# The code of a way that is not taken is moved behind each engine's last instruction

**Profile.** One profiled execution on the slowest core, in us unless ns is written; L12 is line 12 of the kernel. 1 busy time (PEld: TensorE's weight loads), 2 busy tenths in 40 slices (PEclk: granted clock), 3 DMA queues, 4 the chain that ended last, 5 costly groups with the idle time before them and its releaser, 6 DMA issues.

```text
span 263.7 us, 5787 instructions; the slowest of 8 cores (258.4 to 263.7 us)
## 1 busy us (share of the span) xinstructions
PE 227.2 (86%) x2131; PEld 180.7 (69%) x2131; DVE 196.8 (75%) x617; ACT 161.6 (61%) x434; POOL 105.9 (40%) x106
## 2 busy tenths in 40 slices
PE   0766999979999999999699993799918999999795
PEld 0435687868888887888577862786605888868664
DVE  3369659897888999999987963846994789726903
ACT  3243559869888888888759821489807422553210
POOL 0121219885784749676420005005970250240400
PEclk9996899999999999999989999599986999999957
DMA  7999552027201532122000004000000000000000
GB/s 148 261 240 286 173 61 82 0 82 199 60 25 30 167 104 66 42 62 61 2 4 0 4 1 127 4 1 0 2 1 0 0 0 4 0 2 0 2 0 20
DMA packets 7875, 15.33 MB, mean 58 GB/s; under 512 B 1440, under 2 KB 4768, under 8 KB 7840
## 3 DMA queue, kind: packets, MB, share of 16 engines
q1 hardware_dynamic: 7840, 14.89, 21.0%
HBM read 14.75 MB, written 0.13 MB: 56 GB/s over the span
## 4 chain that ended last, share of the span: by engine, by line
PE 56%; DVE 21%; ACT 8%; issue 7%; DMA 3%; POOL 3%; SPq 1%; POOLq 0%; DVEq 0%
PE psT L1554 9%; PE psOK L1493 8%; PE psOK L1501 7%; DVE arena L1293 5%; PE psOK L1568 5%; PE psS L1538 4%; PE psS L1751 4%; DMA arena<-wk 3%; PE psOK L1589 2%; DVE stat L935 2%; PE psT L1751 2%; PE psOK L1576 2%; PE psT L1470 1%; DVE arena L947 1%; ACT arena L733 1%
## 5 line engine op out<-in xcount | busy, mean ns | idle before, releaser
L733 ACT ACTIVATE arena<-arena 128x256 f32<-128x256 f32 x112 | 55.5, 501 | 0.7 <-DVE arena L1043 0.7
L1043 DVE CUSTOM_DVE_ANT_0 arena<-psS,arena 128x256 f32<-128x256 f32 x128 | 46.5, 419 | 3.8 <-issue 3.8
L531 POOL TENSOR_TENSOR cl<-arena,ch 128x1024 fp32r<-128x1024 f32 x8 | 20.8, 2602 | 41.4 <-DVE ch L989 41.4
L741 ACT COPY arena<-psT 128x512 f32<-128x512 f32 x64 | 33.8, 579 | 2.8 <-PE psT L1554 2.8
L1554 PE MATMUL psT<-cst,arena 128*128 128x128 f32 x256 | 34.2, 277 | 0.5 <-ACT arena L741 0.5
L1554 PEld LDWEIGHTS psT<-cst,arena 128*128 128x128 f32 x256 | 30.0, 142 | 3.1 <-ACT arena L741 0.8
L581 POOL TENSOR_TENSOR arena<-arena,cst 128x256 f32<-128x256 f32 x16 | 11.0, 689 | 39.2 <-DVE arena L1049 39.0
L1293 DVE SCALAR_TENSOR_TENSOR arena<-arena,vec 128x1024 f32<-128x1024 f32 x9 | 19.8, 2204 | 5.7 <-ACT arena L824 5.5
L1470 PE MATMUL psT<-cst,arena 128*128 128x128 f32 x32 | 7.1, 388 | 17.7 <-DVE arena L947 17.7
L1501 PE MATMUL psOK<-wvh,ch 128*128 128x256 f32 x64 | 20.0, 312 | 2.1 <-DVE KL L1026 2.1
L733 ACT ACTIVATION_READ_ACCUMULATOR arena<-arena 128x1 f32 x112 | 21.6, 193 | 0.0
(11 more groups left out here) (244 smaller groups left out, 592.0 us busy)
## 6 DMA issues: line engine op xcount, KB each, us to landing
arena<-ctx_tail SPq DMA_DIRECT2D x8, 512.0 KB, 4.1
win_then_head<-mask_head SPq DMA_DIRECT2D x8, 384.0 KB, 3.8
arena<-mask_tail SPq DMA_DIRECT2D x8, 256.0 KB, 6.3
X<-x SPq DMA_DIRECT2D x4, 256.0 KB, 6.7
win_then_head<-winT SPq DMA_DIRECT2D x1, 1024.0 KB, 12.9
arena<-wqkv SPq DMA_DIRECT2D x1, 768.0 KB, 4.5
late_weights<-woutT SPq DMA_DIRECT2D x1, 512.0 KB, 14.4
arena<-wq SPq DMA_DIRECT2D x1, 256.0 KB, 7.0
```

Of the source, the lines that this page charges most:

```text
L531: pool.tensor_tensor(cl[h][:, :, :], ctx_t[h], ch[h][:, :, :].bitcast(F32), ALU.subtract).then_inc(cl_ready, 1)
L733: act.activation(SM[g % 2][:, k, :], SM[g % 2][:, k, :], ACT.Exp, bias=least(g, k), scale=-1.0, accum_out=sums[:, g % 4, k:k + 1]).then_in ...
L741: act.copy(PT[g % 2][:, 2 * h:2 * h + 2].rearrange("p k t q -> p (k t q)"), psT[h][:, :]).then_inc(pt_ready, 1)
L1043: dve.tensor_tensor_reduce(SM[g % 2][:, k, :], ps_s[k][:, TAIL * (g % 2):TAIL * (g % 2) + TAIL], msk_b[s % 2][:, TAIL * j:TAIL * j + TAIL] ...
```

**Starting point.**

| what | value |
|---|---|
| time, median of 3 runs | 263.93 us (263.33 to 265.19) |
| span of the profiled execution, slowest core (core 1) | 263.7 us |
| spans of the 8 cores | 258.4 to 263.7 us |
| TensorE busy | 227.2 us (86%) |
| VectorE busy | 196.8 us (75%) |
| ScalarE busy | 161.6 us (61%) |
| GpSimd busy | 105.9 us (40%) |
| chain that ended last | PE 56%, DVE 21%, ACT 8%, issue 7%, DMA 3%, POOL 3% |
| instruction queues q8 and q14 | 19 and 16 packets, 0.31 and 0.13 MB |

**Reference program.**

```python
x = x + xattn(_layernorm(x), ctx_1024, ctx_1024, mask, wq, bq, wk, bk, wv, bv, wo, bo)
x = x + attn(_layernorm(x), W_in, conv_w, conv_b, W_x, A_log, D, W_out)
x = x + ffn(_layernorm(x), g_info, W_qkv, W_proj, b_proj)

# in xattn: the mask takes keys out of the softmax
scores = jnp.where(mask[:, None, :, :] == 0, NEG, scores)
# the given mask is the same for all 64 rows of a batch, and 0 for a head of at least 768 keys
mask = jnp.where(jnp.broadcast_to(_validS2[:, None, :], (16, 64, 1024)), 0, 1).astype(jnp.int32)
```

**Change tried.** On each of the five engines `with eng.If(flag > 0): general_way()` becomes `with aside(...)` around all that the engine still has to do. `aside` makes two blocks of code: `rest`, with that remainder, laid out right behind the conditional branch, and `general` behind it, which ends in a branch back to `rest`. `rest` ends in a branch to `done`, behind `general`. No operation, wait or buffer is changed; the lines of the remainder are only indented.

```diff
+        @contextmanager
+        def aside(eng, name, wanted, general_way):
+
+            on = [eng.engine]
+            eng.br_cond(wanted, on_true=f"{name}_general", on_false=f"{name}_rest")
+            with nc.body(f"{name}_rest", valid_engines=on):
+                yield
+                eng.br(f"{name}_done")
+            with nc.body(f"{name}_general", valid_engines=on):
+                general_way()
+                eng.br(f"{name}_rest")
+            nc.switch_bb(f"{name}_done")
+
...
-            with sp.If(load_flag(sp) > 0):
-                general_way()
-
-
-            sp.wait_ge(x1_ready, SETS + 1)
...
+            with aside(sp, "sp", load_flag(sp) > 0, general_way):
+
+
+                sp.wait_ge(x1_ready, SETS + 1)
+                sp.dma_start(wqkv_s, wqkv.rearrange("(c p) n -> p c n", p=P)).then_inc(wqkv_in, 16)
+                sp.wait_ge(out_ready, 1)
+                sp.dma_start(out, OUT).then_inc(out_done, 16)
+                sp.wait_ge(out_done, 16)
...
-            with pool.If(load_flag(pool) > 0):
-                general_way()
...
+            with aside(pool, "pool", load_flag(pool) > 0, general_way):
...
-            with act.If(load_flag(act) > 0):
-                general_way()
...
+            with aside(act, "act", load_flag(act) > 0, general_way):
...
+            with aside(dve, "dve", general > 0, general_way):
...
+            with aside(pe, "pe", general > 0, general_way):
```

More of the change, by code:

```diff
@@ L12 @@
-from contextlib import ExitStack
+from contextlib import ExitStack, contextmanager
 import numpy as np
@@ L651, in _ @@
[L651 to L664, removed]
@@ L667, in _ @@
[L667 to L681, removed]
@@ L920, in _, with conv_input, conv_tap, conv_silu @@
-            for k, (rows, pairs) in enumerate(TILES_3):
-                w = pairs.stop - pairs.start
-                act.wait_ge(t3_mm, k + 1)
-                act.copy(PT3[:, pairs, 0:rows], ps_p3[(2, 0, 1)[k]][:, 0:w * rows].rearrange("p (j q) -> p j q", j=w)
-                         ).then_inc(pt3_ready, 1)
+            with aside(act, "act", load_flag(act) > 0, general_way):
+                act.preload_act_table(ACT.Sqrt)
+                act.wait_ge(aggr_step, 2 * NT)
+                act.activation(std[:, :], mv[:, :, 1], ACT.Sqrt, bias=eps_c[:, :]).then_inc(ln_std_ready, NT)
+                for g in range(NT // 2):
+                    ln_evac(1, g)
+                act.wait_ge(bb_mm, 1)
+                act.activation(qgn, bank[3][:, 0:NC], ACT.Sqrt).then_inc(qg_std, 1)
+                act.preload_act_table(ACT.Silu)
+                act.wait_ge(pad_ready, 1)
+                def conv_input(c):
+                    for n in range(2):
+                        act.wait_ge(xc_mm, 2 * c + n + 1)
+                        act.activation(CV[:, c, HALF * n:HALF * n + HALF], xc_bank[2 * c + n], ACT.Identity,
+                                       bias=vec[:, V_CB + c:V_CB + c + 1],
+                                       scale=vec[:, V_CW + TAPS * c + TAPS - 1:V_CW + TAPS * (c + 1)]).then_inc(tap_last, 1)
+                        act.copy(XCP[:, c, 8 * n:8 * n + 8, TAPS - 1:],
+                                 xc_bank[2 * c + n].rearrange("p (b s) -> p b s", b=8)).then_inc(xc_ready, 1)
+                def conv_tap(k):
+                    act.wait_ge(xc_ready, 2 * (CONV_POOL + 1))
+                    act.activation(tap_product(k).rearrange("p (b s) -> p b s", b=B), XCP[:, CONV_POOL, :, k:k + S], ACT.Copy,
+                                   scale=vec[:, V_CW + TAPS * CONV_POOL + k:V_CW + TAPS * CONV_POOL + k + 1]).then_inc(tap_ready, 1)
+                def conv_silu(c):
+                    if c == CONV_POOL:
+                        act.wait_ge(pool_conv_step, TAPS - 1)
+                    else:
+                        act.wait_ge(conv_step, (TAPS - 1) * (CONV_DVE.index(c) + 1))
+                    act.activation(XCS[:, c, :], CV[:, c, :], ACT.Silu).then_inc(xcs_ready, 1)
+                def z_silu(u):
+                    n, c = u // EC, u % EC
+                    act.wait_ge(z_mm, u + 1)
+                    act.activation(Z[:, c, HALF * n:HALF * n + HALF], rot[c], ACT.Silu).then_inc(z_ready, 1)
+                conv_input(0)
+                conv_input(1)
+                conv_tap(0)
+                conv_input(2)
+                conv_silu(CONV_ORDER[0])
+                conv_tap(1)
+                conv_input(3)
+                conv_tap(2)
+                z_silu(0)
+                conv_silu(CONV_ORDER[1])
+                z_silu(1)
+                conv_silu(CONV_ORDER[2])
+                z_silu(2)
+                conv_silu(CONV_ORDER[3])
+                act.preload_act_table_set("natural_log_exp_and_others")
+                act.wait_ge(w2_in, W2_ALL)
+                act.activation(a_exp[:, :], alog[:, :], ACT.Exp).then_inc(aexp_ready, 1)
+                act.wait_ge(dbl_mm, 1)
+                act.activation(t_abs, x_delta, ACT.Abs).then_inc(abs_ready, 1)
+                act.wait_ge(abs_ready, 1)
+                act.activation(t_exp, t_abs, ACT.Exp, scale=-1.0).then_inc(abs_ready, 1)
+                act.wait_ge(abs_ready, 2)
+                act.activation(t_ln, t_exp, ACT.Ln, bias=1.0).then_inc(sp_step, 1)
+                act.wait_ge(delta_ready, 1)
+                act.wait_ge(a_ready, 1)
+                act.activation(dA, delta, ACT.Exp, scale=a_neg[:, :]).then_inc(dA_ready, 1)
+                act.preload_act_table(ACT.Silu)
+                for u in range(EC - 1, 2 * EC):
+                    z_silu(u)
+                act.preload_act_table(ACT.Sqrt)
+                def queries3(n):
+                    for c in range(NC):
+                        u = NC * n + c
+                        act.wait_ge(q3_mm, u + 1)
+                        act.copy(Q3[:, c, HALF * n:HALF * n + HALF], ps_q3[u]).then_inc(q3_ready, 1)
+                        act.activation(SQ[:, c, HALF * n:HALF * n + HALF], ps_q3[u], ACT.Square).then_inc(q3_ready, 1)
+                for t in range(NT - 2):
+                    ln_std(2, t)
+                ln_evac(2, 0)
+                ln_evac(2, 1)
+                ln_std(2, NT - 2)
+                ln_std(2, NT - 1)
+                ln_evac(2, 2)
+                queries3(0)
+                ln_evac(2, 3)
+                act.wait_ge(kv3_mm, 1)
+                act.copy(V3, ps_v3).then_inc(v3_ready, 1)
+                queries3(1)
+                act.wait_ge(sim_mm, 1)
+                act.activation(n2, ps_n2, ACT.Sqrt).then_inc(n2_std, 1)
+                for c in range(NC):
+                    act.wait_ge(st3_mm, c + 1)
+                    act.copy(ST3[:, HC * c:HC * c + HC, :].rearrange("p h q -> p (h q)"), ps_st3[c]).then_inc(st3_ready, 1)
+                for c in range(NC):
+                    act.copy(STR3.rearrange("p (h q) -> p h q", h=H)[:, HC * c:HC * c + HC, :],
+                             ps_st3[c].rearrange("p (h q) -> p h q", h=HC)[:, :, 0:REG]).then_inc(st3_ready, 1)
+                act.preload_act_table(ACT.Exp)
+                for k, (rows, pairs) in enumerate(TILES_3):
+                    if k < 2:
+                        act.wait_ge(sm3_ready, k + 1)
+                    else:
+                        act.wait_ge(least3_off, 1)
+                    act.activation(P3[0:rows, pairs, :, :], SM3[0:rows, pairs, :, :], ACT.Exp, scale=-1.0).then_inc(p3_ready, 1)
+                for k, (rows, pairs) in enumerate(TILES_3):
+                    w = pairs.stop - pairs.start
+                    act.wait_ge(t3_mm, k + 1)
+                    act.copy(PT3[:, pairs, 0:rows], ps_p3[(2, 0, 1)[k]][:, 0:w * rows].rearrange("p (j q) -> p j q", j=w)
+                             ).then_inc(pt3_ready, 1)
@@ L1260, in general_way @@
                 leave_general(dve)
-            with dve.If(general > 0):
-                general_way()
-            dve.wait_ge(ln_std_ready, 2 * NT)
-            dve.reciprocal(rstd[:, :], std[:, :]).then_inc(ln_rstd, NT)
-            for t in range(NT):
-                ln_apply(1, t, XN2)
-            dve.tensor_tensor(qsq, qg, qg, ALU.mult).then_inc(qg_step, 1)
-            for g in range(NT // 2):
-                ln_low(1, g)
-            dve.wait_ge(qg_std, 1)
-            dve.reciprocal(qgn, qgn).then_inc(qg_step, 1)
@@ L1327, in add_mixer @@
-            def add_mixer(t):
-                dve.wait_ge(out2_mm, t + 1)
-                dve.tensor_tensor(X[:, t, :], X1[:, t, :], out_bank[t], ALU.add).then_inc(x2_ready, 1)
-            first, second = range(NT // 2), range(NT // 2, NT)
-            for t in first:
-                add_mixer(t)
-                if t > 0:
-                    dve.wait_ge(x2_ready, t)
-                    ln_stats(2, t - 1)
-                if t > 1:
-                    ln_aggregate(2, t - 2)
-            dve.wait_ge(x2_ready, len(first))
@@ L1367, in _ @@
-            ln_inverse(2, NT - 1)
-            ln_apply(2, NT - 1, XN3)
-            for g in (2, 3):
-                ln_low(2, g)
```

(194 more changed lines are left out.)

590 lines of the change are left out of this document (225 added, 365 removed).

**Effect.** Run time went down by 1.0%.

The changed kernel takes 261.60 us (median of 5 runs), the kernel before, beside it on the same chip, 264.11 us. The ratio is 0.9897, with a 95% interval from 0.9868 to 0.9927: faster by 1.0%. The span of the slowest core went from 263.7 to 259.4 us in the profiled executions, which overstates it: the mean span of the eight cores went from 260.57 to 257.79 us.

What follows compares the result with a forecast made beforehand. VectorE was taken to bound the kernel where the change acts, with 4.96 us of issue on the chain. 263.9 - 4.4 (gap) - 1.2 (clock and transposes) + 1.2 (end branches) = 259.5 us, between 257.5 and 262.8.

Steps and rivals of the forecast that it cites:

- the side that was forecast: Whole kernel: faster by over 1%, chance 0.77; within 1% 0.15, slower by over 1% 0.08.
- the main step: VectorE between the first layer's last variance and L1266's reciprocal: 4.96 us of issue is code fetch; 4.4 us off the chain.
- The term for the clock and the transposes: TensorE's two groups of eight transposes: clock mostly stays full, VectorE's eight normalized tiles pace them; 1.2 us gained.
- the end of the program: Branch ending every engine: four partly hidden behind the last DMA, SyncE's open; costs 1.2 us, between nothing and 2.49.
- The rival: At VectorE's branch: untaken stalls like taken, 4.96 us stay, end branches add 2.5 us, 266.0 us; slower by over 1%: 0.08.

**Why the prediction was right, and where it missed.**

The forecast was 259.5 us with a range of 257.5 to 262.8; measured were 261.6 us, 1.0% below the kernel before. The time is inside the range and on the side that was forecast, and the main step was right. The rest of the sum was not: the forecast gain was 4.4 us, and the mean span fell by 2.78. The term for the clock and the transposes missed by 1.4 us, and 1.0 us was lost in two later stages that the sum had at nothing; the gap gave 0.3 us more and the end of the program took 0.5 us less than forecast, which hid a part. The width of the range covers this, not the sum.

**The main cause of the gain: code fetched across a far jump, while a large load ran. Right, and a little short.** The prediction read VectorE's 4.96 us of issue, between its last variance and the reciprocal, as the fetch of code from behind its branch over the general way, and priced its removal at 4.4 us. The mean gap of the eight cores was 5.23 us, and it fell to 0.50 us: 4.73 us. That the distance of the jump made it, and not the branch itself, is shown by cutting the skipped code to one instruction with all branches left in place: the gap fell to 0.50 us as well, and the kernel took 260.31 us. That the load had a share is shown by delaying the load of wqkv (768 KB) in the kernel before until after the reciprocal: with the jumps untouched the gap fell to 2.87 us, and the kernel took 261.45 us against 264.35, as much of a gain as the whole change. The packet of instructions that VectorE waits for started 3.23 us after the last variance beside the load and 0.97 us after it without. The Trainium skill, in "Runtime: NRT & Kernel Launch", section "Instruction fetch mechanics", says that instructions are prefetched purely in sequence, and that a taken branch whose target is outside the current window stalls until that target has been fetched. The near and the far jump agree, 0.50 against 5.23 us.

**The rival fell.** The strongest way to the other side was that an untaken branch stalls as much as a taken one. The conditional branch, still there and not taken, left 0.50 us between the variance and the reciprocal on every core, and 0.3 us of that is ScalarE's root. (By its own terms, 263.9 + 2.5, this rival came to 266.4 us and not to the 266.0 that it named.)

**The clock and the transposes: wrong sign.** The prediction counted 1.2 us for a clock that stays at full, with the transposes paced by VectorE's tiles. In fact the stage from the reciprocal to the first projection of the second layer went from 4.83 to 4.99 us. The step that failed is the one that took the tiles at their old 2.67 us. They had been that fast because they began at 165.58, when GpSimd had finished writing its constants at 163.5; the five microseconds of waiting had kept the two apart. Starting at 160.15 they run beside GpSimd, and one tile of 128x256 took 1.34 us against a median of 0.41, so the eight took 3.60. Two groups of instructions of the changed kernel, line L958, core 4, and of the same line where GpSimd is held back (durations are least, median and greatest of 24):

```profile
L958 DVE TENSOR_SCALAR arena<-X,mv,rstd x24: 381/406/1337, 5.4 to 223.6; 128x256 f32<-128x256 f32 x24
```

```profile
L959 DVE TENSOR_SCALAR arena<-X,mv,rstd x24: 383/408/413, 6.2 to 222.3; 128x256 f32<-128x256 f32 x24
```

TensorE was idle for 1.33 us ahead of the first transposes and for 0.86 us behind the slow tile, and on five of eight cores its clock fell to half (1.2 GHz) at the transposes after all, for 3.4 us against 6.8 before. The three cores that kept full clock took 4.53 us for the stage, the five 5.09 to 5.61. Holding GpSimd's constants back until the tiles were done, and nothing else, brought the stage to 3.61 us, kept the clock at full (2.4 GHz) there on all eight cores, and the kernel to 259.39 us. Measured against before, 4.83 - 3.61 = 1.22 us: the predicted 1.2 us were there to be had, and an engine beside the path took them. It is GpSimd's copy of 128x1024 that does it, and not the fills around it: on each of the 40 cores of the five kernels in which the two meet, the slow tile is the one that starts 0.03 to 0.04 us after the copy, and on 39 of them it ends 0.33 to 0.34 us after the copy has ended (0.15 on the other); on core 4 of the changed kernel the copy runs from 161.09 to 162.12 and the tile from 161.12 to 162.46. The three tiles ahead of it ran beside fills of 32x128 and took 0.41 us each; no tile but the slow one took more than 0.52 us on any of the 40. The Trainium skill, in "SBUF — State Buffer", section "Who interferes with whom", says that tensor_scalar can run in a mode in which VectorE uses a second pair of ports, that it then contends with GpSimd for that pair, that whichever issues first has it for the whole instruction, and that the other blocks. The slow tile agrees: it waited out the copy instead of sharing with it.

**A late loss at half clock.** This the prediction did not have: it put every stage behind the transposes at nothing. From VectorE's first convolution step to the issue of the output's store the mean of the cores rose by 0.75 us. It comes in two places, each where a stretch of half clock reaches into dense work of TensorE.

The first is in the second layer, where TensorE waits 6.3 us for VectorE's convolution and the clock falls to half around that pause in every kernel. It was at half for 6.8 us there, before and after, but in the kernel before TensorE was busy for 2.8 to 3.8 us of it, in the changed one for 3.2 to 5.8 us. The three cores that kept full clock through the transposes had 5.6 to 5.8 us, and reached ScalarE's table load for the third layer's exponential 0.6 to 0.8 us later than the others; the mean rose by 0.33 us. Windows of core 1 of the changed kernel behind its pause, and its six matmuls of L1760 against the same six of the kernel before, core 1:

```profile
192.00:196.00 4.00, 3.31 (x26) 1.48 (x27) 1.00 (x4) 3.23 (x6) 0.00 (x0) 0.50 0.01 2
196.00:200.00 4.00, 4.00 (x14) 3.24 (x13) 2.36 (x6) 2.54 (x4) 0.00 (x0) 0.70 0.00 0
```

```profile
195.40 2.93 PE L1760 MATMUL psT<-q_low,win_parts 128*128 128x512 f32 x6
```

```profile
201.44 2.15 PE L1751 MATMUL psT<-q_low,win_parts 128*128 128x512 f32 x6
```

The second is in the third layer, and it is the larger: from that table load to the store the mean rose by 0.42 us. On five of the eight cores of the changed kernel TensorE was busy for 9.3 to 10.1 us there while its clock was at half, and they took 22.0 to 22.3 us; on the other three it was busy for 5.8 to 6.7 us at half clock, and they took 20.8 to 21.1 us. In the kernel before, seven cores were of the shorter kind and one of the longer. The 12 us ahead of the store, core 4 of the kernel before (first) and of the changed kernel (second):

```profile
245.00:257.00 12.00, 9.54 (x62) 6.37 (x62) 4.87 (x14) 1.90 (x4) 1.04 (x1) 0.72 0.01 1
```

```profile
244.50:256.50 12.00, 10.46 (x61) 7.29 (x61) 3.85 (x11) 1.17 (x2) 0.96 (x1) 0.57 0.01 3
```

Together this gives 86.7 us on the three cores with both losses, 86.3 us on the two with the second alone, and 84.7 to 85.1 us on the other three, which is what seven of the eight cores took before (84.9 to 85.1). With GpSimd held back, all eight cores had full clock through the transposes, and yet five of them took 84.8 to 85.0 us here and three 86.6 to 86.7. So early full clock does not by itself bring the late loss; what decides it on a core is not settled.

**The far branches at the end: right in kind, too dear.** The prediction put 1.2 us on the branches behind the last instructions. From the issue of the store to the end of the span it took 2.89 us against 2.15: 0.74 us. It took the jumps of the four engines that end before the output lands as partly hidden, and laid the open part on SyncE, whose branch follows the landing. The failed part is VectorE's jump, which is not hidden: its branch comes with its last instruction, just ahead of the store, and it reaches its end only 2.47 us after the store's issue, where the whole stretch took 2.15 us before. With VectorE alone changed the stretch was 2.78 us. With SyncE alone put back to a branch in the middle it stayed at 2.76 us. SyncE's own jump runs beside VectorE's and ends 0.17 us behind it, so that it adds 0.13 us at most; what it would cost by itself no run shows. The output's landing is also seen 0.3 us later (1.7 against 1.4 us). Without any general way, so with no far branch in the middle or at the end, the stretch was 2.14 us and the kernel took 260.17 us.

**Added up**, from means of the cores: -4.73 + 0.16 + 0.23 + 0.75 + 0.74 = -2.85 us, and -2.78 in the mean span, as the last variance came 0.07 us later. The time, which is that of the slowest core, fell by 2.71 us (264.11 to 261.40).

**What to carry to other kernels.**

Read "issue" in front of the first instruction behind a branch over long code as a code fetch, and ask two things of it: how far the jump goes, and which load runs beside it, for moving the load away gave as much here as moving the code. Change all engines that meet behind the branch together, since with VectorE alone changed the kernel took 263.59 against 264.35 us, under a third of the gain. And when a wait of several microseconds goes, look at what the other engines did during it: their work will now fall on the first instructions behind it, and one wait that holds GpSimd back was worth another 2.0 us.

**What the runs showed of the hardware that was not expected.**

- Fetches of instructions got no priority over a running load of 768 KB: no packet of instructions in 2 us with 183 packets of data on the slowest core, a packet that started 3.23 us after the last variance instead of 0.97, and a gap of 5.23 us that was 2.87 us without the load.
- Engines do not stop at the same place behind a far jump. VectorE stopped at once; TensorE, with VectorE alone changed, ran 15 transposes and then stopped, for 1.65 us on the slowest core, 0.30 to 0.90 us on six and not at all on one.
- A single VectorE operation of 0.41 us takes 1.34 us when it starts just behind a GpSimd copy of 1.04 us, and ends 0.33 us after it; beside GpSimd's fills of 32x128 it takes at most 0.52 us.
- The far branch behind an engine's last instruction is not free: VectorE's end came 2.47 us after the store was issued, instead of ahead of it.
